# A macaron block with a state-space scan: another order of items between the feed-forwards, segment sums in fp32r, scores of all chunks at once, the skip added by TensorE

## What was changed

- Between the feed-forwards the items stand in another order. The splits of the weights (`high`, `low`) are all placed from the first feed-forward on, three instead of two an iteration; the `once_root` pair stands ahead of the scan; the last batch of normed tiles uses other banks.
- The turns of the prefix alternate between ScalarE with GpSimd and VectorE, and its sums take 4 products instead of 10.
- Segment sums: the spread log decays are split in a high part (GpSimd) and a low part (ScalarE, eight scaled copies of the mask a chunk), and each half is two fp32r products instead of one f32 product.
- Scores, turned B and the sums of the decays are done once for all four chunks (`scores`), their exponent too.
- The skip: GpSimd multiplies the unturned xs by D, and TensorE turns the result into the accumulator ahead of the products of the chunk. The copy by ScalarE and the add by VectorE are gone.

The dispatch of the new items in the engines' loops is left out below.

```diff
@@ -133,9 +133,10 @@
         taps, cbias = sb("taps", [P, CT, TAPS]), sb("cbias", [P, CT])
-        carry, d_row = sb("carry", [P, 1]), sb("d_row", [P, NH])
+        carry, d_row, d_col = sb("carry", [P, 1]), sb("d_row", [P, NH]), sb("d_col", [P, DT])
         dtb, alog, a_root, a_inf = (sb(n, [P, NH]) for n in ("dtb", "alog", "a_root", "a_inf"))
-        skip = sb("skip", [P, NH, HD])
+        skip = sb("skip", [P, DT, P])
+        after_r, da_hi, da_lo = sb("after_r", [P, P], F32R), sb("da_hi", [P, GROUP * NH], F32R), sb("da_lo", [P, GROUP * NH], F32R)
         after, upto, ones = sb("after", [P, P]), sb("upto", [P, P]), sb("ones", [P, P])
...
@@ -161,7 +162,7 @@
         after_sum = sb("after_sum", [P, GROUP * NH])
-        bt, edec = sb("bt", [P, NS + 2 * NH]), sb("edec", [P, 2 * NH])
+        sums, edec = sb("sums", [P, 2, GROUP * NH]), sb("edec", [P, 2, GROUP * NH])
         ss, ve_y, rstd_y = sb("ss", [P, 1]), sb("ve_y", [P, 1]), sb("rstd_y", [P, 1])
...
@@ -210,10 +210,13 @@
         own_xn = blocks(own_room[:, :], D)
-
-        a_upto = blocks(own_room[:, :], P)
+        a_upto = d_h_lo[:, :, :].rearrange("p r (t n) -> p (r t) n", n=P)
         sz = h_room[:, :, :].rearrange("p a n -> p (a n)")[:, 0:GROUP * DI].rearrange("p (t n) -> p t n", n=DI)
+        room = h_room[:, :, :].rearrange("p a n -> p (a n)")
+        g_mask = room[:, GROUP * DI:GROUP * DI + GT].rearrange("p (c n) -> p c n", n=P)
+        bt = room[:, GROUP * DI + GT:GROUP * (DI + P + NS)].rearrange("p (c n) -> p c n", n=NS)
+        a_upto_lo = [room[:, 0:HALF, :] for room in (hT_hi, hT_lo)]
         pre_dtx = [room[:, n:n + HALF, :].rearrange("p a n -> p (a n)") for room in (decay, mix) for n in (0, HALF)]
...
@@ -729,7 +734,7 @@
-                if k == end:
+                if base == 0 and not within(k + 2):
                     h_high()
                     h_magnitude()
                 else:
@@ -750,9 +755,13 @@
             if starting and i < base or within(k + 2) and not starting:
                 h_magnitude()
             others(3)
-            h_rest_high()
+            last_of_first = base == 0 and k == end - 1
+            if not last_of_first:
+                h_rest_high()
             if within(k) and k != LAST and not (base > 0 and i == base - 1):
                 gate_silu_act(act, k, before(k - 2))
+            if last_of_first:
+                h_rest_high()
             if starting and i == base:
...
@@ -993,7 +1002,14 @@
+        def skip_factors_act(act):
+            for half in range(2):
+                which = slice(half * HD, (half + 1) * HD)
+                act.activation(d_col[which, :], d_row[which, :].rearrange("p (c two) -> p two c", two=2)[:, half, :], ACT.Copy)\
+                   .then_inc(d_col_ready, 1)
+
         def exponent_act(act):
+            skip_factors_act(act)
             act.wait_ge(const_ready, 2)
...
@@ -1059,7 +1075,10 @@
-            return ip[0:2] if b == 0 else (yx, seg[0])
+            return ip[0:2] if b == 0 else (yx, seg[0]) if b == 1 else (sc[:, 0:GT], sc[:, 0:GT])
+
+        def turned_columns(b, kt):
+            return columns(b) if b < 2 else slice(kt * P, (kt + 1) * P)
...
@@ -1070,10 +1089,10 @@
             if b > 1:
-                pe.wait_ge(m_xlo_ready, b * KD)
+                pe.wait_ge(dt_used, PREFIX + 1)
             for kt in range(KD):
                 for t in batch(b)[1]:
-                    m = pe.transpose(m_turned(b)[kt][:, tile(t)], normed(b, t)[:, kt * P:(kt + 1) * P], ident[:, :])
+                    m = pe.transpose(m_turned(b)[kt][:, tile(t if b < 2 else kt)], normed(b, t)[:, kt * P:(kt + 1) * P], ident[:, :])
                 m.then_inc(m_xt_ready, 1)
         def m_affine_act(act, b):
@@ -1082,21 +1101,22 @@
                 act.activation(minus_ln1[:, :], ln1_wc[:, :], ACT.Copy, scale=-1.0).then_inc(minus_ready, 1)
                 act.wait_ge(minus_ready, 1)
             for kt in range(KD):
-                act.wait_ge(m_xt_ready, b * KD + kt + 1)
-                act.activation(m_turned(b)[kt][:, columns(b)], m_turned(b)[kt][:, columns(b)], ACT.Identity,
+                act.wait_ge(m_xt_ready, b * KD + (kt + 1 if b < 2 else KD))
+                bank = m_turned(b)[kt][:, turned_columns(b, kt)]
+                act.activation(bank, bank, ACT.Identity,
                                scale=minus_ln1[:, kt:kt + 1], bias=ln1_bc[:, kt:kt + 1]).then_inc(m_xa_ready, 1)
         def m_split_act(act, b):
             for kt in range(KD):
                 act.wait_ge(m_xa_ready, b * KD + kt + 1)
-                act.activation(m_xT_hi[BATCHES[b][0]][:, kt, columns(b)], m_turned(b)[kt][:, columns(b)], ACT.Copy)\
+                act.activation(m_xT_hi[BATCHES[b][0]][:, kt, columns(b)], m_turned(b)[kt][:, turned_columns(b, kt)], ACT.Copy)\
                    .then_inc(m_xhi_ready, 1)
         def m_split_dve(dve, b):
             g = BATCHES[b][0]
             for kt in range(KD):
-                dve.wait_ge(m_xhi_ready, b * KD + kt + 1)
-                dve.tensor_tensor(m_xT_lo[g][:, kt, columns(b)], m_turned(b)[kt][:, columns(b)],
+                dve.wait_ge(m_xhi_ready, b * KD + (kt + 1 if b < 2 else KD))
+                dve.tensor_tensor(m_xT_lo[g][:, kt, columns(b)], m_turned(b)[kt][:, turned_columns(b, kt)],
                                   m_xT_hi[g][:, kt, columns(b)].bitcast(F32), ALU.subtract).then_inc(m_xlo_ready, 1)
...
@@ -1286,11 +1306,9 @@
             pe.wait_ge(masks_ready, 5)
-            for t in range(GROUP):
-                for later in range(t, GROUP):
-                    m = pe.matmul(sc[:, t * NH:(t + 1) * NH], (after if later == t else ones)[:, :],
-                                  da[:, PREFIX, later * NH:(later + 1) * NH], start=(later == t),
-                                  stop=(later == GROUP - 1))
+            for back in range(GROUP):
+                m = pe.matmul(sc[:, 0:(GROUP - back) * NH], (ones if back else after)[:, :], da[:, PREFIX, back * NH:GROUP * NH],
+                              start=(back == 0), stop=(back == GROUP - 1), skip_group_check=True)
             m.then_inc(pre_sum_ready, 1)
...
@@ -1303,17 +1321,16 @@
             pe.wait_ge(xs_ready, PREFIX * CT + CT)
-            if t > PRE_EARLY:
-                pe.wait_ge(pre_dtx_late, t - PRE_EARLY)
-            elif t > 0:
-                pe.wait_ge(pre_x_ready, t)
+            if t > 0:
+                pe.wait_ge(pre_x_ready if turned_by_act(t - 1) else pre_dtx_late, (t - 1) // 2 + 1)
             for ct in range(DT):
                 pe.transpose(tr[:, tile(ct)], xs_prefix[:, ct, tile(t)], ident[:, :])
             pe.wait_ge(pre_exp_ready, 1)
             pe.transpose(sc[:, P:P + NS], xs_prefix[0:NS, CT - 1, tile(t)], ident[0:NS, 0:NS]).then_inc(pre_t_ready, 1)
-        PRE_EARLY = 2
+        def turned_by_act(t):
+            return t % 2 == 1
...
@@ -1321,14 +1338,13 @@
         def pre_turn_pool(pool, t):
-            if t == 0:
-                pool.wait_ge(pre_scale_ready, 1)
-            pool.wait_ge(pre_x_ready, t + 1)
+            pool.wait_ge(pre_scale_ready, 1)
+            pool.wait_ge(pre_x_ready, t // 2 + 1)
             pool.tensor_tensor(heads(pre_dtx[t]), heads(pre_dtx[t]), spread(after_sum[:, t * NH:(t + 1) * NH], HD),
                                ALU.mult).then_inc(pre_dtx_ready, 1)
         def pre_turn_dve(dve, t):
-            if t == PRE_EARLY:
+            if t == 0:
                 dve.wait_ge(pre_scale_ready, 1)
             dve.wait_ge(pre_t_ready, t + 1)
             dve.tensor_copy(pre_bt[:, t, :], sc[:, P:P + NS]).then_inc(pre_bt_ready, 1)
@@ -1337,10 +1353,7 @@
         def pre_state_pe(pe, t):
             pe.wait_ge(pre_bt_ready, t + 1)
-            if t < PRE_EARLY:
-                pe.wait_ge(pre_dtx_ready, t + 1)
-            else:
-                pe.wait_ge(pre_dtx_late, t + 1 - PRE_EARLY)
+            pe.wait_ge(pre_dtx_ready if turned_by_act(t) else pre_dtx_late, t // 2 + 1)
             if t == 0:
...
@@ -1359,32 +1372,78 @@
                 pool.wait_ge(seg_ready, ch * 2)
+            if ch == 0:
+                pool.wait_ge(da_hi_ready, 1)
+                pool.tensor_tensor(da_lo[:, :], da[:, OWN, :], da_hi[:, :].bitcast(F32), ALU.subtract).then_inc(da_lo_ready, 1)
             pool.tensor_tensor(a_upto, upto[:, :].unsqueeze(1).to_broadcast([P, NH, P]),
-                               spread(da[:, OWN, ch * NH:(ch + 1) * NH], P), ALU.mult).then_inc(au_ready, 1)
+                               spread(da_hi[:, ch * NH:(ch + 1) * NH].bitcast(F32), P), ALU.mult).then_inc(au_ready, 1)
+
+        def spread_a_act(act, ch):
+            if ch == 0:
+                act.wait_ge(dt_ready, OWN + 1)
+                act.activation(da_hi[:, :], da[:, OWN, :], ACT.Copy).then_inc(da_hi_ready, 1)
+                act.wait_ge(da_lo_ready, 1)
+                act.wait_ge(masks_ready, 5)
+            else:
+                act.wait_ge(seg_ready, ch * 2)
+            for hd in range(NH):
```

(178 more changed lines are left out.)

## The program it belongs to

```python
def block(x):                                   # x: (4, 1024, 256)
    x = x + 0.5 * ffn(layernorm(x), w_gate, w_up, w_down)      # quantized to FP4 in blocks of 16
    x = x + mamba2(layernorm(x) * ln1_w + ln1_b)
    x = x + mlp(layernorm(x) * ln2_w + ln2_b)   # gelu, 256 -> 1024 -> 256
    x = x + 0.5 * ffn(layernorm(x), w_gate, w_up, w_down)      # 256 -> 2 x 704 -> 256
    return x

def mamba2(x):                                  # 8 heads of 64, state of 64
    z, xBC, dt = split(x @ in_proj_w.T)         # 512, 640, 8 columns
    dt = softplus(dt + dt_bias)
    xs, B, C = split(silu(causal_conv4(xBC) + conv_b))
    dA = exp(-exp(A_log) * dt)
    # per token: h = dA * h + (dt * xs) B ;  y = C . h
    y = scan(dA, dt[..., None] * xs, B, C) + D_param * xs      # the skip
    y = y * silu(z)
    y = y * rsqrt(mean(y * y) + EPS) * norm_w
    return y @ out_proj_w.T
```

## Where the time went without the edit

| | us |
|---|---|
| median of 3 runs | 291.88 (291.82 to 292.41) |
| the profiled execution, its own time | 292.37 |
| its span on the slowest core (core 3) | 290.6 |
| spans of the 8 cores | 287.4 to 290.6 |
| busy on core 3: TensorE / VectorE / ScalarE / GpSimd | 223.3 / 200.3 / 146.9 / 145.9 |

### Profiler output for the unedited kernel

The page is one execution under the profiler, slowest core; times in us unless marked ns, Lnnn a source line. Parts: engine busy times, 40 slices in busy tenths (PEclk is TensorE's granted clock), DMA queues, the critical chain, the costliest instruction groups (busy, mean ns, idle before and its releaser), DMA issues.

```text
span 290.6 us, 3653 instructions; the slowest of 8 cores (287.4 to 290.6 us)
## 1 busy us (share of the span) xinstructions
PE 223.3 (77%) x1182; PEld 174.1 (60%) x1182; DVE 200.3 (69%) x423; ACT 146.9 (51%) x312; POOL 145.9 (50%) x205
## 2 busy tenths in 40 slices
PE   0049768699999697957949886799977996968785
PEld 0026555587887496744837452567557996756774
DVE  4889999869897675619560863557995457696581
ACT  2245656267775446873286345303455455544442
POOL 2575677556767444337455057945442043524540
PEclk9999799699999869995996999559999999999999
DMA  6997100000000000000000000000000000000001
GB/s 190 268 317 194 22 0 2 2 0 0 2 0 1 2 0 0 3 0 0 0 0 0 20 0 0 1 3 0 0 0 2 1 2 0 1 0 2 0 18 54
DMA packets 8050, 8.07 MB, mean 28 GB/s; under 512 B 2592, under 2 KB 7200, under 8 KB 8032
## 3 DMA queue, kind: packets, MB, share of 16 engines
q1 hardware_dynamic: 7216, 7.06, 8.7%
q10 hardware_dynamic: 816, 0.79, 0.9%
HBM read 7.19 MB, written 0.52 MB: 27 GB/s over the span
## 4 chain that ended last, share of the span: by engine, by line
PE 35%; DVE 26%; ACT 17%; POOL 12%; issue 7%; DMA 1%; ACTq 1%; SPq 0%; DVEq 0%; POOLq 0%
PE gu L300 5%; PE gu L301 5%; PE gu L302 5%; POOL hq L545 3%; POOL hq L548 2%; DVE h_room L644 2%; DVE h_room L577 2%; DVE w L403 2%; DMA w<-in_L_ffn_w_gate 1%; ACT h_magic L326 1%; PE hT_ps L312 1%; PE hT_ps L307 1%; DVE gu L317 1%; PE gu L1347 1%; ACT d_h L1628 1%
## 5 line engine op out<-in xcount | busy, mean ns | idle before, releaser
L300 PE MATMUL gu<-gu_hi,f_xT_hi 128*128 128x512 f32 (+1 forms) x72 | 30.8, 427 | 4.4 <-DVE h_room L644 2.6
L545 POOL TENSOR_TENSOR hq<-h_magic,h_room 128x704 f32<-128x704 bf16 (+1 forms) x12 | 18.5, 1544 | 26.4 <-DVE h_room L644 26.4
L301 PE MATMUL gu<-gu_lo,f_xT_hi 128*128 128x512 f32 (+1 forms) x72 | 29.2, 405 | 0.0
L302 PE MATMUL gu<-gu_hi,f_xT_lo 128*128 128x512 f32 (+1 forms) x72 | 29.0, 403 | 0.0
L531 POOL TENSOR_TENSOR xq<-x_magic,f_xn 128x256 f32<-128x256 bf16 x12 | 8.3, 692 | 24.9 <-DVE f_xn L636 24.9
L300 PE MATMUL xd<-dn_hi,hT_hi 128*128 128x256 f32 x60 | 18.8, 313 | 1.4 <-ACT hT_lo L719 0.7
L300 PEld LDWEIGHTS gu<-gu_hi,f_xT_hi 128*128 128x128 f32 x72 | 15.0, 208 | 7.4 <-DVE h_room L644 3.3
L307 PE MATMUL gu<-ident,wq 128*128 128x128 f32 x24 | 5.2, 356 | 16.3 <-POOL wq L418 14.9
L301 PE MATMUL xd<-dn_lo,hT_hi 128*128 128x256 f32 x60 | 17.2, 286 | 0.0
L302 PE MATMUL xd<-dn_hi,hT_lo 128*128 128x256 f32 x60 | 17.1, 285 | 0.0
L577 DVE TENSOR_TENSOR h_room<-h_room,gu 128x704 f32<-128x704 f32 x12 | 10.5, 877 | 8.9 <-ACT h_room L661 8.9
(11 more groups left out here) (319 smaller groups left out, 792.2 us busy)
## 6 DMA issues: line engine op xcount, KB each, us to landing
in_raw<-in_L_attn_in_proj_w SPq DMA_DIRECT2D x1, 1160.0 KB, 12.4
fc_raw<-in_L_attn_fc_w SPq DMA_DIRECT2D x1, 1024.0 KB, 19.1
pj_raw<-in_L_attn_proj_w SPq DMA_DIRECT2D x1, 1024.0 KB, 19.9
X<-in_L_attn_x ACTq DMA_DIRECT2D x3, 256.0 KB, 13.8
w<-in_L_ffn_w_down SPq DMA_DIRECT2D x2, 352.0 KB, 8.4
out_raw<-in_L_attn_out_proj_w SPq DMA_DIRECT2D x1, 512.0 KB, 17.0
out_x<-X SPq DMA_DIRECT2D x4, 128.0 KB, 1.7
w<-in_L_ffn_w_gate SPq DMA_DIRECT2D x1, 384.0 KB, 3.4
```

What stands on the lines that cost most here:

```text
L300: pe.matmul(out, w_hi, m_hi, start=start, stop=False, skip_group_check=shared)
L301: pe.matmul(out, w_hi, m_lo, start=False, stop=False, skip_group_check=shared)
L302: return pe.matmul(out, w_lo, m_hi, start=False, stop=stop, skip_group_check=shared)
L545: pool.tensor_tensor(hq[:, odd, cols], h_magic[:, odd, cols], h[:, odd, cols], ALU.subtract)\
```

## Forecast, written ahead of the run

Between the feed-forwards one long chain over all engines was taken to bound the time. Terms 5 + 2 + 4 - 1.5 + 2 + 1 = 12.5 us, cut to 10, gave 282 us, range 274 to 290 us.

## On the chip

New time over old: 0.947, so faster.

The changed kernel takes 277.53 us (median of 4 runs, 274.45 to 278.06) beside 292.14 us for the kernel before (4 runs on the same chip): ratio 0.947, 95% interval 0.940 to 0.955, that is 14.6 us less. The profiled execution took 278.06 us, its span is 276.3 us on the slowest core. Some executions, mostly with the cores of one die at a lower clock, take some per cent longer (once 304.6 us, with the new scan in the old order, where the other nine runs took 289.1 to 291.5 us), and the ratios and intervals here leave them out.

The account below looks back on a forecast made before the run.

Parts of the forecast that it names:

- The order: Between the feed-forwards: the new order of convolutions and channels was to give perhaps 1 us more.
- part back, 2 us: TensorE's granted clock, 0.82 and 0.71 in two stretches: with fewer holes ahead of them, part was expected back, 2 us.
- The skip off the path: Scan chunks: skip prepared ahead and added by TensorE; about 1.5 us a chunk leaves the path, 5 us over four.
- Less work on TensorE: Scan: fp32r segment products and scores done once shed about 1 us a chunk, perhaps half on the path, 2 us.
- Chunk 0: First scan chunk: roots and splits come earlier, ending ScalarE's 5.22 us wait ahead of the rounding; frees about 4 us.
- Splits in the first feed-forward: Weight splits moved into the first feed-forward were to cost about 1.5 us there.

## Afterwards

### Why the prediction was right in its total and wrong in its parts

The forecast was 282 us, in a range of 274 to 290; 277.5 us were measured. It added up 14 us of gains, 11 of them in the scan (5 for the skip, 2 for less work on TensorE, 4 in chunk 0), took off 1.5 us, cut the 12.5 us to 10, and gave the order of the items 1 us of its own and some part of 2 us for the clock. **The main cause of the measured 14.6 us is the order of the items between the feed-forwards.** With the new order and the small changes ahead of the scan, but the old scan, the kernel takes 272.5 us (20 us less than before); with the new scan in the old order it takes 291.0 us (1.6 us less). On the median core the first state of the scan (called H) is written 14.8 us earlier than before, at 152.1 instead of 166.9 us. The small changes ahead of the scan (sums of the prefix in 4 products, alternating turns, other banks) have a part in this: with them and the new scan, but in the old order, H comes 3.3 us earlier. The order without them was not run.

**The order ("perhaps 1 us").** This is the step that failed by most. Its 14.8 us fall in three places.

First, 2.5 us by the sixth residual. Before, ScalarE waited for GpSimd's root behind a weight split, and the feed-forward waited for ScalarE. The row before and the row after, timeline of ScalarE:

```profile
97.59 1.71 ACT L1050 ACTIVATE m_xn<-m_xn,rstd 128x256 f32<-128x256 f32 x4 [3.33 <-POOL rstd L1019]
```
```profile
94.08 1.71 ACT L1066 ACTIVATE m_xn<-m_xn,rstd 128x256 f32<-128x256 f32 x4
```

With the root put back behind the split, the sixth residual comes 2.8 us later again.

Second, another 6.6 us by the eighth residual. Before, ScalarE did three weight splits, waited for a channel's product, scaled the next tokens and loaded a table before the exponentials of the step sizes; VectorE stood in its queue at the reciprocal of their result, with the residual of the last tile behind it. Timeline of the kernel before:

```profile
121.74 1.66 ACT L473 ACTIVATE fc_hi<-fc_raw 128x512 fp32r<-128x512 f32 x3
...
124.97 0.78 ACT L1181 ACTIVATE xs_prefix<-gu,cbias,taps 128x512 f32<-128x512 f32 x1 [1.57 <-PE gu L302]
125.65 1.20 ACT L1086 ACTIVATE gu<-gu,ln_bc,minus_ln 128x384 f32<-128x384 f32 x2
...
126.87 1.28 ACT L998 ACT_TABLE_LOAD   x1
...
129.03 0.32 ACT L1241 ACTIVATE dq<-du,two 128x32 f32<-128x32 f32 x1
...
129.38 0.35 DVE L1245 RECIPROCAL dq<-dq 128x32 f32<-128x32 f32 x1 [6.04 <-ACT dq L1241]
```

After, the table is loaded at 117.78 and the residual goes first:

```profile
117.78 1.28 ACT L1014 ACT_TABLE_LOAD   x1
...
118.51 0.42 DVE L878 SCALAR_TENSOR_TENSOR X<-xd,X 128x256 f32<-128x256 f32 x1 [1.33 <-PE xd L307]
...
120.29 0.35 DVE L1265 RECIPROCAL dq<-dq 128x32 f32<-128x32 f32 x1 [0.68 <-ACT dq L1261]
```

Putting the reciprocal alone back ahead of the residual costs 1.6 us there, and 0.3 us at H. The rest of the 6.6 us hangs on the order of ScalarE's items; it was not undone item by item, so that share is read from the traces.

Third, 5.7 us between the eighth residual and H (39.2 to 33.5 us). Before, TensorE stood still twice (4.8 and 4.2 us, its holes), and each time it worked at the lower clock afterwards. Timeline of TensorE before:

```profile
132.55 0.66 PE L1076 MATMUL gu<-ident,own_room 128*128 128x128 f32 x2 [4.82 <-ACT own_room L1050]
...
135.56 0.63 PE L300 MATMUL gu<-o_xT_hi,in_hi 128*8 128x512 f32 x1
...
152.03 1.11 PE L1311 MATMUL gu<-ident,xs_prefix 128*128 128x128 f32 x4 [4.15 <-ACT xs_prefix L1282]
```

After, no hole there is over 1.4 us and all cores run at the upper level. With idle products, which feed nothing, in these two holes of the kernel before, and nothing else changed, this stretch shrank by 4.3 us, and on the four cores where the clock then stayed up it took 34.5 us: most of the third part came through the clock. The small changes ahead of the scan overlap with it: in the old order, with the new scan, the stretch took 36.0 us, with 9.3 to 10.0 us still at the lower level. The Trainium skill (TensorE: Matmul & The Clock Gate, Part 1) describes a gate with these two levels that follows how busy the array has recently been; these rows agree. The forecast's "part back, 2 us" for the clock was right in kind and, for this stretch, too small.

**The skip off the path ("5 us over the four chunks").** The wait and the add of 1.46 us did go, but most of the gain did not arrive. At the upper clock, from one state H to the next, the old scan in the new order takes 9.6 us (core 0, 174.4 to 184.0) and the new scan 9.2 us (core 0, 170.7 to 179.9): 0.4 us a chunk, not 1.5. Over the whole scan, cores with about 7 us at the lower level took 46.9 us with the new scan (four cores) and 47.7 us with the old one in the new order (two cores), and the new scan writes H 1.6 us later (152.1 instead of 150.5 us). The product of decay and scores, 0.68 us when undisturbed, now starts under GpSimd's 1.90 us spread of the log decays and ends behind it. Timeline of core 2 after:

```profile
177.47 1.90 POOL L1378 TENSOR_TENSOR d_h_lo<-upto,da_hi 128x1024 fp32r<-128x1024 f32 x1
...
177.84 2.07 DVE L1476 TENSOR_TENSOR mix<-decay,h_room 128x512 f32<-128x512 f32 x1
```

With the old scan in the new order it starts later under the same work of GpSimd and takes 1.12 us (core 0):

```profile
176.13 1.90 POOL L1363 TENSOR_TENSOR own_room<-upto,da 128x1024 f32<-128x1024 f32 x1
...
177.46 1.12 DVE L1427 TENSOR_TENSOR mix<-decay,g_mask 128x512 f32<-128x512 f32 x1
```

Ahead of the MLP it is the same with the normed tokens, 0.73 us before (first row, kernel before) and 2.58 us after, when they fall under two sums of GpSimd that now come earlier:

```profile
209.63 0.73 DVE L1560 TENSOR_SCALAR d_xn<-A,mv,rstd 128x256 f32<-128x256 f32 x2
```
```profile
188.36 1.28 POOL L1605 TENSOR_TENSOR xo<-A,pbias 128x512 f32<-128x512 f32 x1
188.54 2.58 DVE L1616 TENSOR_SCALAR d_xn<-A,mv,rstd 128x256 f32<-128x256 f32 x2
189.72 1.26 POOL L1609 TENSOR_TENSOR xo<-xo,X 128x512 f32<-128x512 f32 x1
```

The Trainium skill (SBUF — State Buffer, "SBUF: two separate sides") says that VectorE, with two memory inputs or in a two-port mode, and GpSimd share a port pair that one of them holds for a whole instruction; the rows agree. That this overlap is what eats the gain is read from the traces and was not tested by a run. ScalarE's eight scaled copies took 2.4 us a chunk, where 1.8 us were expected. Timeline of core 0 after:

```profile
163.83 1.28 ACT L1391 ACTIVATE hT_hi<-upto,da_lo 128x128 fp32r<-128x128 f32 x4
...
165.00 1.27 ACT L1391 ACTIVATE hT_lo<-upto,da_lo 128x128 fp32r<-128x128 f32 x4
```

**Less work on TensorE ("2 us").** A half of the segment sums went from 1.02 us to 0.71 us, where half of 1.02 us was expected. Beside the old scan in the new order, TensorE was busy 2 to 4 us less on cores with the same time at the lower level (211.6 to 213.3 us instead of 215.0 to 216.9 us, with 24 us at that level). No run shows that this shortened the path: it may only be more idle time, as VectorE and GpSimd seem to set the pace of a chunk. What was seen is that the clock fell further on some cores and less on others. Two cores of one execution did the same work until 157 us and then parted. Windows of core 0 and of core 2 after:

```profile
145.00:157.00 12.00, 9.95 (x45) 5.51 (x43) 5.53 (x11) 8.72 (x23) 6.09 (x5) 1.00 0.05 12
157.00:167.00 10.00, 8.77 (x51) 5.72 (x50) 8.02 (x11) 8.19 (x24) 6.56 (x7) 1.00 0.00 1
```
```profile
145.00:157.00 12.00, 9.95 (x45) 5.50 (x43) 5.52 (x11) 8.70 (x23) 6.09 (x5) 1.00 0.05 12
157.00:167.00 10.00, 9.65 (x31) 6.44 (x30) 4.28 (x7) 5.38 (x16) 4.44 (x6) 0.51 0.00 1
```

Core 0 ended at 266.8 us, core 2 at 276.3, with 23.5 us more at the lower level. What parted them stays open. Between the feed-forwards, with either scan in the new order, the clock first fell at this place, at 156 to 159 us: with the old scan on all eight cores, for about 7 us, with the new one on five, for about 7 us on four of them and about 14 us on core 2. The mean of the eight cores over the scan was lower with the new scan (6 us instead of 9), so here it is the core that fell furthest that makes the time longer. Whether the new scan's smaller work is what spreads the cores was not tested. That the spread comes through the clock was: with 23 idle products in the holes around and in the scan the first fall is gone on all eight cores, and the same kernel takes 271.1 us instead of 277.5.

**Chunk 0 ("about 4 us").** ScalarE's wait of 5.22 us for the roots and the weight split behind it are gone from there, as forecast. Of the time from H to the first output of the scan only 1.6 us went on the median core (17.7 to 16.1 us), and 3.6 us (17.7 to 14.1 us) once the holes were filled: the rest was lost to the clock. The rounding of the turned y shows it: before, it began 12.8 us after H (core 3, 181.83 us); with the old scan in the new order still 12.8 us after H (152.34 us), now behind a TensorE at the lower clock; with the new scan and the clock up 10.2 us after H (152.17 us). Rows of ScalarE, core 0 with the old scan in the new order and core 0 after:

```profile
165.09 0.60 ACT L1502 ACTIVATE f_xT_hi<-gu 128x512 fp32r<-128x512 f32 x1 [2.16 <-PE gu L1493]
```
```profile
162.38 0.60 ACT L1557 ACTIVATE f_xT_hi<-gu 128x512 fp32r<-128x512 f32 x1
```

The roots and the splits were not moved alone, so how much of the 3.6 us is theirs and how much the new scan's is not shown.

**Splits in the first feed-forward ("cost about 1.5 us").** Too dear, as far as the fifth residual shows: it comes at 96.7 instead of 96.2 us.

**The sum.** On the median core 14.8 us were gained up to H and 5.9 us in the scan (52.3 to 46.4 us), and 2.4 us were given back behind it (66.7 to 69.1 us, with 3.9 to 6.5 us at the lower clock there instead of 0 to 3.8): 18.3 us. The slowest core lay 2.2 us above the median before and 6.2 us after, which takes 4.0 us off again: 14.3 us, beside 14.6 measured. That the total lay near the forecast is luck: a missed gain of the order stood against a scan that gave less.

### What to carry to other kernels

Where engines walk through one list in program order, look for the longest idle time ahead of a short instruction: what stands in the queue behind it is what is late, and moving items costs nothing. Before taking work off TensorE, see whether it sets the pace; where it doesn't, the idle time that is left can lower its clock, and a core's share of lower-level time, stage by stage, says whether a difference is the change's or the clock's. Look at the median core beside the slowest one, for a clock that falls on one core alone sets the time of all. Run the parts of a change alone as well: here the new scan took 5 us from what the rest of the change had won.
